# A decoder of six attentions: masks in 32 by 32 pieces from turned copies, and a new order of the first loads

**Profiler page.** One profiled execution on the slowest core, in us unless ns is written; L12 is line 12 of the kernel. 1 busy time (PEld: TensorE's weight loads), 2 busy tenths in 40 slices (PEclk: granted clock), 3 DMA queues, 4 the chain that ended last, 5 costly groups with the idle time before them and its releaser, 6 DMA issues.

```text
span 181.6 us, 4488 instructions; the slowest of 8 cores (175.1 to 181.6 us)
## 1 busy us (share of the span) xinstructions
PE 161.9 (89%) x1616; PEld 120.4 (66%) x1616; DVE 108.7 (60%) x310; ACT 70.1 (39%) x173; POOL 70.3 (39%) x104
## 2 busy tenths in 40 slices
PE   8899299998899999998999798884899998989994
PEld 3676176778678989774656566553665775659892
DVE  5273505668746756385575999789656595673400
ACT  2203305456554405361351464412245443356250
POOL 3020200359364587399963968234001303011200
...
GB/s 120 164 192 171 325 329 245 284 364 361 351 295 256 77 0 0 5 0 0 4 0 4 0 0 4 0 2 0 4 0 4 2 0 4 0 4 0 5 29 29
DMA packets 4885, 16.49 MB, mean 91 GB/s; under 512 B 896, under 2 KB 2432, under 8 KB 3712
## 3 DMA queue, kind: packets, MB, share of 16 engines
...
HBM read 15.94 MB, written 0.26 MB: 89 GB/s over the span
## 4 chain that ended last, share of the span: by engine, by line
PE 66%; issue 9%; DMA 8%; DVE 5%; ACT 3%; SPq 3%; POOL 2%; DVEq 0%; POOLq 0%
PE bank L680 18%; PE bank L672 18%; DMA ctx_t<-in_ctx_t 8%; PE bank L667 7%; PE bank L737 6%; PE bank L766 6%; PE bank L781 5%; PE bank L747 3%; PE bank L727 2%; ACT probs L920 2%; POOL root L566 1%; PE bank L724 1%; SPq L480 1%; DVE neg_max L1000 1%; DVE weight L1110 1%
## 5 line engine op out<-in xcount | busy, mean ns | idle before, releaser
L1000 DVE TENSOR_REDUCE neg_max<-bank 128x4 f32<-128x512 f32 x40 | 25.0, 684 | 11.5 <-PE bank L737 11.5
L920 ACT ACTIVATE probs<-bank 128x512 f32<-128x512 f32 x40 | 20.9, 605 | 25.4 <-PE bank L766 21.3
L680 PE MATMUL bank<-x_t,weights_A 128*128 128x128 f32 x128 | 17.8, 281 | 2.5 <-ACT x_t L882 1.0
L566 POOL TENSOR_TENSOR root<-var_eps,halves 128x1 f32<-128x1 f32 x10 | 5.5, 550 | 37.4 <-DVE var_eps L1030 37.4
L680 PEld LDWEIGHTS bank<-x_t,weights_A 128*128 128x128 f32 x128 | 16.0, 191 | 5.6 <-issue 4.1
L781 PE MATMUL bank<-probs,v_one_A 128*32 128x128 f32 x384 | 16.2, 292 | 1.6 <-ACT probs L920 1.4
L672 PE MATMUL bank<-weights_A,o_t 128*128 128x256 f32 x48 | 14.3, 397 | 1.1 <-ACT o_t L934 0.5
L680 PEld LDWEIGHTS bank<-x_t,weights_F 128*128 128x128 f32 x128 | 14.9, 192 | 0.3
L680 PE MATMUL bank<-x_t,weights_F 128*128 128x128 f32 x128 | 15.1, 275 | 0.0
L672 PE MATMUL bank<-weights_F,probs 128*128 128x256 f32 x64 | 15.0, 380 | 0.0
L737 PE MATMUL bank<-k_eo_A,q_t 32*128 32x256 f32 x192 | 14.4, 416 | 0.5 <-DVE q_t L1101 0.4
...
## 6 DMA issues: line engine op xcount, KB each, us to landing
...
```

The lines of the kernel that those rows point to most:

```text
L566: ins = nc.gpsimd.tensor_tensor(root[x][:], of, power, ALU.pow)
L680: mm = nc.tensor.matmul(dst[:, 128 * f:128 * f + 128], w[:, c, 128 * f:128 * f + 128], tokens_t[:, c, :], start=(c == 0), stop=(c == KC - 1))
L920: nc.scalar.activation(dst, scores(x, s, j)[:], ACT.Exp).then_inc(done["act", "exp"], 1)
L1000: nc.vector.tensor_reduce(group_max(x, j), src, AX_X, ALU.max, negate=True).then_inc(done["dve", "max"], 1)
```

**Timings so far.**

| what | before |
|---|---|
| median of three runs | 183.57 us |
| the profiled execution's own time | 183.41 us |
| its span on the slowest core (core 7) | 181.6 us (other cores 175.1 to 180.1) |
| TensorE matmul busy | 161.9 us (89%) |
| VectorE busy | 108.7 us (60%) |
| ScalarE busy | 70.1 us (39%) |
| GpSimd busy | 70.3 us (39%) |
| chain that ended last: PE, issue, DMA | 66%, 9%, 8% |
| mean granted TensorE clock of core 7 | 0.97 |
| read from HBM by a core | 15.94 MB, in the first 62 us or so |

**Task.**

```python
def attention(xq, xkv, wq, wk, wv, wo, mask):        # every attention, A0 to A5
    q, k, v = split_heads(xq @ wq), split_heads(xkv @ wk), split_heads(xkv @ wv)
    scores = einsum('bhqd,bhkd->bhqk', q, k) / 4
    scores = where(mask, scores, -inf)
    return merge_heads(softmax(scores) @ v) @ wo

# A0: x on x,   mask = causal & padding of keys        (mask "self")
# A1: x on ctx, mask = padding of keys                 (mask "key")
# F0: relu feed-forward
# A2: x on ctx, mask = mask_BxSxS2_ik1, one 128x128 of int32 per batch, for all heads   (mask "pair")
# A3: x on ctx, scores * fside, mask per head          (mask "drop")
# A4: x on ctx, no mask
# A5: x on x,   mask = mask_SxS_bk1, one 128x128 of bytes for all batches and heads     (mask "shared")
# F1: gelu feed-forward; a layer norm stands between each two stages
```

**Change tried.** In A0, A2 and A5 each mask of a bank is now written by four matmuls of 32 partitions and 32 columns of weights each, 512 columns wide, where one of 128 by 128 stood. The four pieces of bank j take rows `(g + j) % 4` of the array and columns g, so that the 16 pieces of four banks lie on 16 different parts of it. For this the masks are held in copies that are turned by 32 j rows, for both directions. The copies of "pair" and "shared" come from the host (pair grows from 64 to 512 KB a batch, shared from 16 to 128 KB); those of the causal mask are made on VectorE by 32 small copies at the start. The conversions of "pair" and "shared" move from VectorE to GpSimd and are eight times as long; the raw "pair" lies in the space of the weights of F1, whose load waits for them. The padding of keys is left out of A0's second mask and added as the bias of its exponentials. The contexts are loaded ahead of A1's weights, and of these the key and value part first. All tables of orders but SYNC are new.

```diff
-0.warm.begin.12:0 0.xT.A0.0:0 0.xT.A0.1:1 0.Q.A0.0:2 1.xT.A0.0:3 1.xT.A0.1:4 0.Q.A0.1:5 1.Q.A0.0:6 1.K.A0:7 1.Q.A0.1:0
-1.M.A0:1342 1.S.A0 0.K.A0:6 1.V.A0:7 0.V.A0:0 1.mT.A0 1.MT.A0 0.M.A0:7506 1.ST.A0 0.S.A0 1.K.A1:2 1.V.A1:4 1.PV.A0.2
-1.PV.A0.0 1.PV.A0.3 1.PV.A0.1 0.mT.A0 0.MT.A0 1.oT.A0.1:3 1.oT.A0.0:1 0.ST.A0 1.nT.A0.0:2 1.nT.A0.1:4 1.O.A0.0:3
...
+0.warm.begin.12:0 0.xT.A0.1:0 0.xT.A0.0:1 0.Q.A0.0:2 1.xT.A0.0:3 1.xT.A0.1:4 0.Q.A0.1:5 1.K.A0:6 1.Q.A0.0:7 1.Q.A0.1:0
+1.M.A0:1345 1.S.A0 0.K.A0:6 0.V.A0:7 1.V.A0:0 1.mT.A0 1.MT.A0 0.M.A0:2760 0.S.A0 1.ST.A0 1.PV.A0.0 1.PV.A0.1 0.mT.A0
+1.PV.A0.2 1.PV.A0.3 0.MT.A0 1.oT.A0.0:4 1.oT.A0.1:5 0.ST.A0 1.nT.A0.1:1 1.nT.A0.0:3 1.K.A1:5 1.O.A0.0:4 1.O.A0.1
...
-1.flag.A0 1.k_one.A0 0.flag.A0 0.k_one.A0 1.root.LN0 1.k_one.A1 0.bias.A2 0.root.LN0 0.join.A2 0.k_one.A1 1.flag.A1
-0.join.F0 1.res.A1 0.res.A1 0.bias.A3 0.join.A3 0.k_one.A2 0.drop.A3.0 1.k_one.A2 1.root.LN1 0.flag.A1 0.bias.A4
-0.root.LN1 1.res.F0 1.drop.A3.0 1.side.A3.0 1.drop.A3.1 1.root.LN2 1.side.A3.1 0.res.F0 0.bias.A5 0.root.LN2
-0.drop.A3.1 0.res.A2 0.drop.A3.3 0.side.A3.1 1.res.A2 1.drop.A3.2 1.drop.A3.3 1.side.A3.3 0.drop.A3.2 0.side.A3.0
...
+1.k_one.A0 0.flag.A0 1.flag.A0 0.k_one.A0 0.join.F0 1.root.LN0 0.bias.A2 0.root.LN0 0.k_one.A1 1.k_one.A1 0.join.A2
+1.flag.A1 1.mask.pair 1.k_one.A2 0.mask.pair 1.res.A1 0.flag.A1 1.root.LN1 0.bias.A3 0.drop.A3.3 0.drop.A3.0 0.res.A1
+0.root.LN1 1.res.F0 0.drop.A3.1 0.res.F0 1.root.LN2 0.mask.shared 0.drop.A3.2 1.drop.A3.2 0.bias.A4 0.root.LN2
+1.drop.A3.1 0.res.A2 1.res.A2 1.drop.A3.3 1.side.A3.3 0.k_one.A2 0.join.A3 0.side.A3.3 0.side.A3.1 1.drop.A3.0
...
-        self_rows = sb("self_rows", [128, B, N], BF16)
-        pair_raw = per_batch("pair_raw", [128, N], I32)
-        pair_rows = per_batch("pair_rows", [128, N], BF16)
-        sxs_raw = sb("sxs_raw", [128, N], U8)
-        sxs_rows = sb("sxs_rows", [128, N], BF16)
+        causal_turned = sb("causal_turned", [128, GROUPS, N], BF16)
+        causal_t_turned = sb("causal_t_turned", [128, GROUPS, N], BF16)
+        self_turned = per_batch("self_turned", [128, GROUPS, N], BF16)
+        pair_raw = [weights["F1"][:, 1024 * x:1024 * x + 1024].bitcast(I32) for x in range(B)]
+        pair_turned = per_batch("pair_turned", [128, 2, GROUPS, N], BF16)
+        sxs_raw = sb("sxs_raw", [128, 2, GROUPS, N], U8)
+        sxs_turned = sb("sxs_turned", [128, 2, GROUPS, N], BF16)
...
-        def mask_rows(x, s):
-
-            return dict(self=self_rows[:, x, :], key=key_rows[:, x, :], pair=pair_rows[x][:], shared=sxs_rows[:])[ATTN[s]["mask"]]
+        def turned(x, s, keys_first):
+            if s == "A0":
+                return causal_t_turned if keys_first else self_turned[x]
+            return (pair_turned[x] if s == "A2" else sxs_turned)[:, int(keys_first), :, :]
...
-            queue.dma_start(pair_raw[x][:], whole("ik", x)).then_inc(pairs_loaded[x], 16)
+            queue.dma_start(pair_raw[x], dram["ik"][x:x + 1].rearrange("a p n -> (a p) n")).then_inc(pairs_loaded[x], 16)
...
-            return 32 if ROWS[s] else 16
+            return 48 if s == "A1" else 32 if ROWS[s] else 16
...
-                load_stage(sp, "A1")
                 for x in range(B):
                     load_ctx(sp, x)
+                keys_values = slice(KC * D, 3 * KC * D)
+                sp.dma_start(weights["A1"][:, keys_values], dram["weights_A1"][:, keys_values]).then_inc(second_loaded, 16)
+                for part in (slice(0, KC * D), slice(3 * KC * D, WEIGHT_COLS["A1"])):
+                    sp.dma_start(weights["A1"][:, part], dram["weights_A1"][:, part]).then_inc(stage_loaded["A1"], 16)
+                load_rows(sp, "A1")
                 load_stage(sp, "F0")
...
-                sp.dma_start(sxs_raw[:], dram["sxs"]).then_inc(sxs_loaded, 16)
+                sp.dma_start(sxs_raw[:].rearrange("p t j n -> p (t j n)"), dram["sxs"]).then_inc(sxs_loaded, 16)
                 load_stage(sp, "A5")
+                for x in range(B):
+                    sp.wait_ge(*made(x, "mask", "pair"))
                 load_stage(sp, "F1")
...
-                for t in (id32, causal):
+                for t in (id32, causal, causal_t):
                     nc.gpsimd.memset(t[:], 0.0).then_inc(cleared, 1)
-                pool.wait_ge(cleared, 2)
+                pool.wait_ge(cleared, 3)
...
+                nc.gpsimd.affine_select(out=causal_t[:], in_=causal_t[:], compare_op=ALU.is_ge, fill=MASKED, base=0,
+                                        pattern=[[1, 128]], channel_multiplier=-1).then_inc(made_causal, 1)
...
+                def mask_of(x, s):
+                    if s == "pair":
+                        pool.wait_ge(pairs_loaded[x], 16)
+                        ins = nc.gpsimd.tensor_scalar(pair_turned[x][:].rearrange("p t j n -> p (t j n)"), pair_raw[x], 0.0, MASKED,
+                                                      ALU.is_equal, ALU.mult)
+                    else:
+                        pool.wait_ge(sxs_loaded, 16)
+                        ins = nc.gpsimd.tensor_scalar(sxs_turned[:], sxs_raw[:], 0.0, MASKED, ALU.is_gt, ALU.mult)
+                    ins.then_inc(done["pool", "mask"], 1)
...
+                    elif s == "A1" and part > 0:
+                        pe.wait_ge(second_loaded, 16)
...
+                def turned_masks(x, s, keys_first, groups):
+                    for j in groups:
+                        for g in range(4):
+                            rows_in, rows_out = group_rows((g + j) % 4), group_rows(g)
+                            mm = nc.tensor.matmul(by_head(scores(x, s, j)[rows_out, :]), id16[rows_in, rows_in],
+                                                  turned(x, s, keys_first)[rows_in, j, :].unsqueeze(1).broadcast_to([32, GH, N]),
+                                                  start=True, stop=False, skip_group_check=True)
+                    return mm
                 def masks(x, s):
                     pe.wait_ge(picks_made, 3)
                     mask_ready(x, s)
-                    for j in range(GROUPS):
-                        dst = by_head(scores(x, s, j)[:])
-                        if s == "A1":
-                            mm = nc.tensor.matmul(dst, pick_first[group_rows(j), :],
-                                                  key_rows[group_rows(j), x, :].unsqueeze(1).broadcast_to([32, GH, N]),
-                                                  start=True, stop=False, skip_group_check=True)
-                        elif s == "A3":
-                            pe.wait_ge(*made(x, "drop", s, j))
-                            mm = nc.tensor.matmul(dst, minus_id16[:], drop_rows(x)[:, slots(j), :], start=True, stop=False,
-                                                  skip_group_check=True)
-                        else:
-                            mm = nc.tensor.matmul(dst, id16[:], mask_rows(x, s).unsqueeze(1).broadcast_to([128, GH, N]),
-                                                  start=True, stop=False, skip_group_check=True)
+                    if s in MASKED_TWICE:
+                        mm = turned_masks(x, s, False, range(GROUPS))
+                    else:
+                        for j in range(GROUPS):
+                            dst = by_head(scores(x, s, j)[:])
+                            if s == "A1":
+                                mm = nc.tensor.matmul(dst, pick_first[group_rows(j), :],
+                                                      key_rows[group_rows(j), x, :].unsqueeze(1).broadcast_to([32, GH, N]),
+                                                      start=True, stop=False, skip_group_check=True)
+                            else:
+                                pe.wait_ge(*made(x, "drop", s, j))
+                                mm = nc.tensor.matmul(dst, minus_id16[:], drop_rows(x)[:, slots(j), :], start=True, stop=False,
+                                                      skip_group_check=True)
                     mm.then_inc(done["pe", "M"], 1)
...
-                def masks_t(x, s, groups):
-
-
-                    for j in groups:
-                        mm = nc.tensor.matmul(by_head(scores(x, s, j)[:]), mask_rows(x, s), id16[:].unsqueeze(1).broadcast_to([128, GH, N]),
-                                              start=True, stop=False, skip_group_check=True)
-                    return mm
...
-                        masks_t(x, s, range(1))
+                        turned_masks(x, s, True, range(1))
...
-                        masks_t(x, s, range(1, GROUPS)).then_inc(done["pe", "MT"], 1)
+                        pe.wait_ge(turned_made, 2)
+                        turned_masks(x, s, True, range(1, GROUPS)).then_inc(done["pe", "MT"], 1)
...
                         dst = probs[x][:, slots(j), :].rearrange("p n q -> p (n q)")
-                        if s == "A1":
+                        if s in ("A0", "A1"):
                             act.wait_ge(keys_made, 2)
```

(84 more changed lines are left out.)

53 lines of the change are left out of this document (23 added, 30 removed).

**Forecast.** It took TensorE, busy for 89% of the span, as the bound, with one long wait for the contexts. 183.6 - 3.5 (early loads) - 2 (masks) + 0.5 (GpSimd, loads) = 178.6 us; predicted 178.5 us, range 173.5 to 184.0.

**Outcome.** Change in run time: +1.3%.

| | before | changed |
|---|---|---|
| median of 18 runs each | 183.31 us | 184.99 us |
| ratio of the times | | 1.0128, 95% interval 1.0093 to 1.0164 |
| spans of the eight cores in the profile | 175.1 to 181.6 us, mean 177.9 | 177.7 to 183.8 us, mean 180.4 |
| first mask matmul of A0, mean of the eight cores | 10.5 us | 15.6 us |
| from there to the end of the last matmul, mean | 164.7 us | 162.1 us |

The kernel became 1.3% slower. Each ratio in this document, and each mean over runs, is taken only from executions in which neither half of the chip ran visibly slower than the other and the time was within 1.5% of the best; the medians above are of all runs and lie 0.9% apart. The last two rows split it: behind its first mask the kernel is 2.6 us faster, but that mask comes 5.1 us later. The difference, 2.5 us, is what the mean span grew by.

The account below looks back on a forecast made before the run.

Parts of the forecast that it names:

- the masks: Mask matmuls of three attentions: sixteen pieces take 0.58 us where four matmuls took 0.86; saves some 2.8 us, counted 2.
- 0.5 us lost: GpSimd before A3: three longer mask conversions cost 9 us more, mostly in idle time, plus 1 MB loaded; 0.5 us counted.
- the price of the copies at the start: Start, VectorE: 32 copies and the longer self mask cut the early saving from about 4.5 to 3.5 us.
- the early gain: Start: contexts load first, A1's K and V projections go behind; 6.4 us free, about 4.5 left, 3.5 counted.
- The other side: Whole kernel: pieces cost old 0.86 us, A3's weights 3 us late, copies 2, early gain gone; about 185 us; slower 0.07.

**Why the prediction was wrong.**

The forecast was 178.5 us, 2.6% faster, as the sum of 3.5 us from the early loads, 2 us from the masks and 0.5 us lost. Measured were 184.99 us, 1.3% slower. Two terms failed: the price of the copies at the start, put at no more than 1 us, and the early gain of 3.5 us.

**The main cause: 32 small copies on VectorE ahead of x_t.** The prediction named the copies and took 1 us off the early gain for them and the longer self mask together, without working that out from a row or asking what has to wait behind them. Each copy of 32 partitions by 128 elements takes 0.185 us of its own, and all 32 hold the engine from 3.5 to 9.85 us, while x is transposed by 7.3 us. The new tables also give the first copy of x_t, the transposed x that the projections read, to VectorE, which works through its table in order. TensorE waits 3.0 to 5.2 us for it, on every core, and on core 7 then does its first 24 projection matmuls at a granted clock of 0.50, in 5.7 us instead of 3.3. The first mask comes at 15.6 us instead of 10.5 (mean of the cores). With A0's masks dense and the copies gone it came at 11.3 us, and the time went from 1.3% above the kernel before to 1.5% below it (ratio 0.985, 0.975 to 0.994), although its masks of A0 were the slower, dense ones. With only that x_t moved back to ScalarE, and all copies kept, the mask came at 13.7 us and the ratio was 1.002 (0.995 to 1.009).

The price of so small an operation seems to depend little on how many partitions it covers: the addition of the causal mask on all 128 partitions took 0.22 us in the kernel before, against 0.185 us for a copy on 32. The Trainium skill, "VectorE: DVE Perf Modes", section on the TRN2 errata, says that such operations from SBUF pay a fixed extra time for each instruction, once for one large tile and again for each of many small ones. By that rule the trace agrees: 32 copies of a quarter of the partitions took 6.35 us.

**The early gain: read from one core of one execution.** The prediction took 6.4 us of free time between the maxima at 21.1 us and their transpose at 27.5 us from core 7, and counted 3.5 us of it for the kernel. In that profile only cores 2 and 7 had waited for the contexts (3.3 and 3.5 us); the other six had no such wait. Nor is core 7 the slow one as a rule: over twelve runs of the kernel before on one chip, each of the eight cores was the longest at least once. With the new order of loads alone, in the kernel before, no core waited for the contexts, but the time fell only to 0.994 (0.989 to 1.000) of it, at most about 1 us and not clear of nothing, and the mean core took 0.2 us less. Another core then had a stop of 2.52 us while the loads ran, waiting for nothing that the profile shows, and became the longest. In the changed kernel cores 2 and 7 had such stops, 2.4 and 2.7 us, near 55 us, with a granted clock of 0.57 and 0.50 from 58 to 62 us. When 32 copies were added to the kernel before, its time did not rise (0.997, 0.991 to 1.003), though its mean core took 1.1 us longer; no core waited for the contexts in that profile either. This fits that the two parts of the change work on the same slack: the copies fill what the loads free.

What these stops are was not isolated. The trace has packets of 16 KB on the queue that the profile calls "instruction", about one for each 10 us; one ended at 56.5 us on core 7, 1.5 us before TensorE went on, and in the kernel before with new loads one ended at 25.8 us, 1.4 us before it went on. This is no accident of two cores. The profiles of all eight kernels, 64 cores, hold 33 such stops of 0.7 us or more. All of them lie before 59 us, while the weights are loaded, and 25 end 0.9 to 1.6 us after such a packet did; the other eight end at projections between 33 and 39 us, 2.5 to 7.5 us behind the last packet, and may be something else. For the 25 this fits a late load of TensorE's program beside the weights, but no run changed the program's loads alone. The Trainium skill, "Runtime: NRT & Kernel Launch", section "Instruction fetch mechanics", says that programs are streamed in blocks of 16 KiB, and that crossing a block is mostly hidden. The sizes of the packets agree; that they stay hidden does not hold here if this reading is right.

**The masks: right mechanism, price too high, yield near what was said.** The prediction priced 16 pieces at 0.58 us instead of 0.86, from other matmuls of 32 partitions. They take 0.44 us; those others are 32 rows by 128 columns of the array, while these are 32 by 32 and lie on 16 different parts. The Trainium skill, "TensorEngine Tiling (Array Packing)", section "Overview", has this as 16 independent tiles of 32 by 32; the trace agrees, with 16 matmuls of 0.384 us in 0.44 us. The masks' occupancy fell by 5.6 us, and about 1.5 us of it showed up in A2 and A5. The prediction's reason for counting less than the whole, that the second masks fill a wait for the query maxima anyway, was not tested apart, nor was what the pieces give in A0. Behind its first mask the whole kernel is 2.6 us faster (162.1 against 164.7 us, mean of the cores), and this is not all the masks: with the new loads, orders and conversions but every mask dense, that stretch took 162.6 us. That kernel's cores stopped 1.1 us less each (2.7 against 11.2 us over eight cores), so the pieces give about 1.5 us by this count too, while the step from 164.7 to 162.6 us came with the other parts of the change.

**GpSimd: a small term, not settled.** Three conversions at 3.0 us were forecast and 3.3 to 3.6 us measured, 10.6 us in all. They stand on the chain of waits of the changed kernel (GpSimd has 20% of it), but the kernel with all masks dense keeps them and the extra 1 MB of loads, and over its runs the mean core took 1.1 us less than in the kernel before on the same chip. They are no cause of the loss; whether they cost the half microsecond of the forecast was not tried.

**The other side as it was told**, a time of 185 us, was the right end by partly wrong means: it had the pieces at the old price, which did not happen, and inputs of A3 that come 3 us late, while A3 took 22.2 us on core 3 against 21.8 before. Its copies, put at 2 us, were real and cost more than twice that at the first mask (15.6 us with them, 11.3 without), and its early gain was indeed used up.
